# Edge counting inside layer 0's query and output projections, through a ring of one-hot tiles, with the attention's feature rows formed pair by pair

**Profiler page.** One profiled execution on the slowest core, in us unless ns is written; L12 is line 12 of the kernel. 1 busy time (PEld: TensorE's weight loads), 2 busy tenths in 40 slices (PEclk: granted clock), 3 DMA queues, 4 the chain that ended last, 5 costly groups with the idle time before them and its releaser, 6 DMA issues.

```text
span 1931.8 us, 24018 instructions
## 1 busy us (share of the span) xinstructions
PE 1793.4 (93%) x7984; PEld 1091.3 (56%) x7985; DVE 720.4 (37%) x1790; ACT 391.6 (20%) x1030; POOL 130.2 (7%) x170
## 2 busy tenths in 40 slices
PE   7999999988999986899988999999999999599995
PEld 4556566433333344566657855555588579465563
DVE  4211322498988887211116211151111124522121
ACT  2341220043112222111013321000211211222121
POOL 0000000000000000111124000000000000022221
PEclk9999999999999998899998999999999999799898
DMA  6003100000001013355546101010010022545575
GB/s 191 1 1 118 57 0 1 31 1 1 32 32 45 30 38 147 131 191 189 191 148 175 39 27 49 0 49 1 1 49 1 0 82 87 210 125 138 163 190 134
DMA packets 53755, 149.56 MB, mean 77 GB/s; under 512 B 9394, under 2 KB 20038, under 8 KB 53157
## 3 DMA queue, kind: packets, MB, share of 16 engines
q1 hardware_dynamic: 34101, 88.97, 13.2%
q0 software_dynamic: 12032, 37.59, 7.7%
q10 hardware_dynamic: 7536, 21.85, 3.2%
HBM read 117.92 MB, written 37.83 MB: 81 GB/s over the span
## 4 chain that ended last, share of the span: by engine, by line
PE 80%; DVE 10%; DMA 4%; issue 3%; DVEq 2%; ACT 0%; POOL 0%; ACTq 0%; SPq 0%; POOLq 0%
PE PS L686 24%; PE PS L1005 10%; PE PS L696 8%; PE PS L1115 5%; PE PS L1135 4%; PE PS L759 4%; PE PS L1087 4%; DVE WRA L1760 4%; PE PS L1073 4%; PE PS L1046 4%; PE PS L914 2%; DMA WS<-in_fW 2%; PE PS L923 2%; PE PS L830 2%; DVE WRB L1760 2%
## 5 line engine op out<-in xcount | busy, mean ns | idle before, releaser
L686 PE MATMUL PS<-WS,XT 128*125 128x384 f32 x960 | 312.4, 487 | 1.4 <-issue 1.4
L686 PEld LDWEIGHTS PS<-WS,XT 128*125 128x125 f32 x960 | 179.9, 188 | 128.9 <-issue 2.6
L1005 PE MATMUL PS<-WS,XGT 128*128 x600 | 199.6, 490 | 0.0
L1005 PEld LDWEIGHTS PS<-WS,XGT 128*128 128x128 f32 x600 | 113.1, 192 | 74.5 <-issue 2.2
L696 PE MATMUL PS<-XT,WS 128*128 128x416 f32 (+1 forms) x432 | 151.2, 512 | 0.0
L1760 DVE SCALAR_TENSOR_TENSOR WRA<-RB,U,AT 125x500 f32<-125x500 f32 (+1 forms) x240 | 140.0, 646 | 3.9 <-ACT AT L1243 1.1
L1894 DVE TENSOR_TENSOR YS<-PS,EBB 128x768 f32<-128x768 f32 x48 | 46.0, 957 | 246.1 <-PE PS L1005 191.5
L696 PEld LDWEIGHTS PS<-XT,WS 128*128 128x128 f32 x432 | 81.6, 189 | 69.2 <-issue 69.2
L1115 PE MATMUL PS<-WS,XGT 128*128 x288 | 104.5, 516 | 10.3 <-DMA WS<-in_fW 9.2
L914 PE MATMUL PS<-WRA,F 125*64 125x500 f32 (+1 forms) x480 | 100.9, 539 | 10.7 <-DVE WRA L1760 10.1
L579 POOL DMA_INDIRECT XG<-xn_rows,IDX x53 | 52.1, 983 | 759.4 <-DVEq L1855 642.8
(11 more groups left out here) (310 smaller groups left out, 2051.1 us busy)
## 6 DMA issues: line engine op xcount, KB each, us to landing
WS<-in_ewT SPq DMA_DIRECT2D x8, 2304.0 KB, 10.6
WS<-in_fW SPq DMA_DIRECT2D x16, 1152.0 KB, 8.3
WS<-in_w SPq DMA_DIRECT2D x5, 2304.0 KB, 10.3
expert_rows<-YS ACTq DMA_DIRECT2D x25, 384.0 KB, 2.3
xn_rows<-XN ACTq DMA_DIRECT2D x20, 336.0 KB
RB<-expert_rows SPq DMA_DIRECT2D x12, 488.3 KB
WS<-in_wp SPq DMA_DIRECT2D x2, 2304.0 KB, 11.9
WS<-in_W SPq DMA_DIRECT2D x2, 2304.0 KB, 8.1
```

Source lines behind the costliest of these rows:

```text
L686: last = nc.tensor.matmul(ps[0:T, 0:HC], lhsT[:, k, t * T:(t + 1) * T], w[:, k, b * HC:(b + 1) * HC], start=(k == 0), stop=(k == KC - 1))
L1005: last = nc.tensor.matmul(PS[:, 4 + 2 * a + b, 0:HC], XGT[:, a, k, :], WS[:, bass.ds(slot, 1), k * C + b * HC:k * C + (b + 1) * HC].rearra ...
```

**Starting point.**

| what | value |
|---|---|
| time, median of 3 runs | 1943.1 us (1936.69 to 1950.57) |
| the profiled execution's own time | 1933.66 us |
| span of the profiled execution | 1931.8 us |
| mean granted clock of TensorE | 0.966 |
| PE matmul, busy | 1793.4 us (93%) |
| DVE, busy | 720.4 us (37%) |
| ACT, busy | 391.6 us (20%) |

**Reference program.**

```python
# mix: the linear attention's q, its output and the output projection
q = jax.nn.elu(q) + 1.0
k = jax.nn.elu(k) + 1.0
attn = jnp.einsum('bhnd,bhmd->bhnm', q, k)
attn = attn / jnp.sum(attn, axis=-1, keepdims=True)
out = jnp.einsum('bhnm,bhmd->bhnd', attn, v)
...
out = out @ w_proj + b_proj
# gnn: 20000 edges (src, dst), 12 heads of 64
ft = jnp.einsum('nhd,od->nho', hv, W)
e = jax.nn.leaky_relu(a1[src] + a2[dst], negative_slope=NEG_SLOPE)
m = jax.ops.segment_max(e, dst, num_segments=n)
w = jnp.exp(e - m[dst])
denom = jax.ops.segment_sum(w, dst, num_segments=n)
alpha = w / jnp.maximum(denom[dst], 1e-16)
msg = alpha[:, :, None] * ft[src]
agg = jax.ops.segment_sum(msg, dst, num_segments=n)
out = jax.nn.relu((agg + res).reshape(n, H * DOUT))
```

**Change tried.** The 25 spans are taken out of their own stage. Spans 0 to 12 are counted behind chunks 1 to 13 of the query projection's 18, the other 12 between the steps of the output projection. VectorE puts its tiles into a ring of four turns of three pairs, addressed by a register; the two engines share the ring's counters. Two of the eight PSUM banks are set aside for the spans, and the projections go round the other six. The one-hot tiles lie in weight slots: in the slot of the output weights for the first 13 spans, so that its load now waits for them, and in the query weights' slot after that. Feature rows are formed by pairs of heads: pair 0 at the end of the output projection, pair u + 1 within attention unit u. The bias is added to X, and the table's values are read, during the layer norm and key/value stage.

```diff
-WB = 4
+WB = 2
 SLOTS = 3
+RING = 4
 TURNS = -(-ET // SLOTS)
 TBITS = 1024
 ETP = TURNS * SLOTS
 WSLOTS = 6
+QSPANS = {r: r - 1 for r in range(1, 14)}
+WQ = len(QSPANS)
+TILE_SPANS = [[WQ + t + (t > 3) + (t > 6)] + ([WQ + t + (t > 3) + 1] if t in (3, 6) else []) for t in range(NT)]
+assert [w for t in TILE_SPANS for w in t] == list(range(WQ, NW))
+FILLS = [(p, t0, nt) for p in range(NP) for t0, nt in ((0, 4), (4, 4), (8, 2))]
+FILL_AT = {1: 0, 4: 1, 6: 2}
...
+        self.owner, self.at, self.bank, self.banks = [], {}, [], 8
     def add(self, name, owners):
         self.at[name] = len(self.owner)
-        self.owner += owners
+        for o in owners:
+            self.bank.append(len(self.owner) % self.banks)
+            self.owner.append(o)
+    def last_in(self, b, m):
+        return max((k for k in range(m) if self.bank[k] == b), default=None)
...
+    j.banks = 8 - WB
...
+    cursor[0] = top - XNB * C * 4 - 8192
+    TQ = [sb("TQ_0", [P, 2, 418])]
+    cursor[0] = top - XNB * C * 4 - 8192
+    OHSB = sb("OHSB", [T, RING, SLOTS, P], BF16)
+    assert cursor[0] <= top - XNB * C * 4 - 4096
+    cursor[0] = top - XNB * C * 4 + N * 4 + 24
+    TQ += [sb("TQ_1", [P, 2, 418])]
+    cursor[0] = top - XNB * C * 4
     LO = sb("LO", [T, 3, C])
-    LD = sb("LD", [T, 2, 2 * 3 * 2])
-    assert cursor[0] <= at_base + NT * N * 4
+    cursor[0] = base + KC * C * 4
+    OHKA = sb("OHKA", [T, RING, SLOTS, KW], BF16)
+    OHSA = sb("OHSA", [T, RING, SLOTS, P], BF16)
+    assert cursor[0] <= small
+    cursor[0] = base + 4000
+    OHKB = sb("OHKB", [T, RING, SLOTS, KW], BF16)
+    assert cursor[0] <= base + KC * C * 4
     cursor[0] = base
...
+    RBS = [sb("RB_0", [T, 2, DMAX])]
     cursor[0] = rb_base = base + 5024 + 4 * 2 * DMAX * 4 + 2 * DMAX * 4 + 4 * P * 4 + 64
-    RBS = [sb("RB_0", [T, 2, DMAX])]
+    RBS += [sb("RB_1", [T, 2, DMAX])]
...
-        for u in (2, 3):
-            unit_left(u - 2)
-            load(u)
+        unit_left(0)
+        load(2)
         for n, (w, b) in enumerate(((rwT, rb), (fgT, fbg))):
             sp.dma_start(RWS[:, n], w.rearrange("(k p) e -> p k e", p=P)).then_inc(small_in, 16)
             sp.dma_start(RBI[:, n], b.partition_broadcast(T)).then_inc(small_in, 16)
         spare = 2 * N // P * P
         sp.dma_start(y_d[spare:, :], x[0:ET_MAX * P - spare, :]).then_inc(y_cleared, 16)
+        unit_left(1)
+        sp.wait_ge(at_ready, WQ)
+        load(3)
         rows_d = y_d[0:R_ROWS, :].rearrange("r c -> (r c)")[0:H * N].rearrange("(h n) -> h n", n=N)
         sp.wait_ge(r_out, 16)
-        sp.wait_ge(iota_done, 1)
         for u, (c, p) in enumerate(UNITS):
             t0, nt = DCH[c]
+            if u < 2:
+                unit_left(2 + u)
...
+            if t == 5:
+                pe.wait_ge(table_ready, 1)
+            for v in range(t - 5, NW, NT - 5) if t >= 5 else ():
+                turns_of[v] = nc.tensor.value_load(table[0:1, 1, v:v + 1], min_val=2, max_val=TURNS)
...
+        def span_counted(w):
+            ps = PS[:, 8 - WB + w % WB, 0:KW]
+            OHS, OHK = (OHSA, OHKA) if w < WQ else (OHSB, OHKB)
+            def counted(first):
+                formed = nc.tensor.snap(formed_r, min_val=0, max_val=2 * SLOTS * TURNS * NW)
+                ring = nc.tensor.snap(ring_r, min_val=0, max_val=RING - 1)
+                for k in range(SLOTS):
+                    pe.wait_ge(oh_ready, formed + 2 * k + 2)
+                    nc.tensor.matmul(ps, OHS[:, bass.ds(ring, 1), k, :].rearrange("p a c -> p (a c)"),
+                                     OHK[:, bass.ds(ring, 1), k, :].rearrange("p a c -> p (a c)"),
+                                     start=(first and k == 0), stop=True, skip_group_check=True).then_inc(oh_free, 1)
+                nc.tensor.reg_alu(formed_r, formed_r, 2 * SLOTS, ALU.add)
+                nc.tensor.reg_alu(ring_r, ring_r, 1, ALU.add)
+                nc.tensor.reg_alu(ring_r, ring_r, RING - 1, ALU.bitwise_and)
+            if w >= WB:
+                pe.wait_ge(at_ready, w - WB + 1)
+            counted(True)
+            with nc.tensor.Fori(1, turns_of[w]):
+                counted(False)
+            nc.tensor.matmul(ps[:, 0:16], zeros, zeros[:, 0:16], start=False, stop=True,
+                             skip_group_check=True).then_inc(acc_done, 1)
...
+                if 3 * q + c in QSPANS:
+                    span_counted(QSPANS[3 * q + c])
...
-        def projected(t):
+        def projected(t, b):
             pe.wait_ge(act_emptied, J.emptied("act", J.at[f"lint{t}"] + 1))
-            rows(J.at[f"proj0_{t}"], QT, w, t)
+            ps = begin(J.at[f"proj0_{t}"] + b)
+            for k in range(KC):
+                last = nc.tensor.matmul(ps[0:T, 0:HC], QT[:, k, t * T:(t + 1) * T], w[:, k, b * HC:(b + 1) * HC],
+                                        start=(k == 0), stop=(k == KC - 1))
+            last.then_inc(pe_filled, 1)
         linear(0)
         linear(1)
...
             turned_rows(t)
             if t + 2 < NT:
                 linear(t + 2)
+            span_counted(TILE_SPANS[t][0])
             if t:
-                projected(t - 1)
-        projected(NT - 1)
-        pe.wait_ge(iota_done, 1)
+                projected(t - 1, 0)
+                for v in TILE_SPANS[t][1:]:
+                    span_counted(v)
+                projected(t - 1, 1)
+        def features(f, b):
+            p, t0, nt = FILLS[f]
+            for i in range(nt):
+                last = nc.tensor.matmul(PS[0:T, b, i * P:(i + 1) * P], XT[:, p, (t0 + i) * T:(t0 + i + 1) * T], WBD[:, 0:P],
+                                        start=True, stop=True)
+            last.then_inc(tr_filled, 1)
+        projected(NT - 1, 0)
+        pe.wait_ge(wbd_ready, 64)
+        pe.wait_ge(at_ready, NW)
+        for f in range(2):
+            features(f, 6 + f)
+        projected(NT - 1, 1)
         m = J.at[f"proj0_{NT - 1}"] + 1
         pe.wait_ge(act_emptied, J.emptied("act", m))
         pe.wait_ge(dve_emptied, J.emptied("dve", m))
-        pe.wait_ge(wbd_ready, 64)
...
-        pe.wait_ge(tr_emptied, len(TRR))
+        features(2, 5)
...
+                if u < NP and s in (0, 4, 8):
+                    pe.wait_ge(tr_emptied, 3 * u + s // 4 + 1)
...
+                if u + 1 < NP and s in FILL_AT:
+                    f = 3 * (u + 1) + FILL_AT[s]
+                    pe.wait_ge(tr_emptied, f)
+                    features(f, 7)
...
+        def counts_out(w):
+            act.wait_ge(acc_done, w + 1)
+            nc.scalar.activation(AT[:, :, w * WD:(w + 1) * WD], PS[0:T, 8 - WB + w % WB, 0:KW].rearrange("p (d s) -> p s d", s=NT),
+                                 ACT.Copy).then_inc(at_ready, 1)
...
+            if r in QSPANS:
+                counts_out(QSPANS[r])
...
...
+            for w in TILE_SPANS[t]:
+                counts_out(w)
+        def feature_rows(f, b):
+            p, t0, nt = FILLS[f]
+            act.wait_ge(tr_filled, f + 1)
+            for i in range(nt):
+                for j in range(2):
+                    h = 2 * p + j
+                    nc.scalar.activation(F[:, t0 + i, h, 0:D], PS[0:T, b, i * P + j * D:i * P + (j + 1) * D], ACT.Copy,
+                                         scale=P2[:, t0 + i, h:h + 1])
             nc.scalar.drain().then_inc(tr_emptied, 1)
-        act.wait_ge(iota_done, 1)
+        full(J.at[f"proj0_{NT - 1}"] + 1)
         nc.scalar.activation(F[:, :, :, D:D + 1], P2.unsqueeze(3), ACT.Copy).then_inc(f_ready, 1)
-        for w in range(NW):
-            if w < len(TRR):
-                empty_round(w)
-            act.wait_ge(acc_done, w + 1)
-            nc.scalar.activation(AT[:, :, w * WD:(w + 1) * WD], PS[0:T, w % WB, 0:KW].rearrange("p (d s) -> p s d", s=NT),
-                                 ACT.Copy).then_inc(at_ready, 1)
+        for f in range(3):
+            feature_rows(f, (6, 7, 5)[f])
+        for f in range(3, 6):
+            feature_rows(f, 7)
...
+            if u + 2 < NP:
+                for f in range(3 * (u + 2), 3 * (u + 3)):
+                    feature_rows(f, 7)
...
+            if t == 4:
+                dve.wait_ge(mix_bias, 16)
+            if t >= 4:
+                for w in range(t - 4, NW, NT - 4):
+                    window[w] = nc.vector.value_load(table[0:1, 2, w:w + 1], min_val=2 * TBITS, max_val=(TURNS + 1) * TBITS - 1)
+                for n in ([t - 4, t] if t < 8 else [t]):
+                    V.tensor_tensor(X[:, n, :], X[:, n, :], BB, ALU.add)
...
+        tile_r, end_r, done_r, ring_r = (nc.vector.alloc_register(r) for r in ("tile_r", "end_r", "done_r", "ring_r"))
+        nc.vector.reg_mov(done_r, 0)
+        nc.vector.reg_mov(ring_r, 0)
+        V.drain().then_inc(oh_free, RING * SLOTS)
+        def hot_rows(w):
+            OHS, OHK = (OHSA, OHKA) if w < WQ else (OHSB, OHKB)
+            nc.vector.reg_alu(tile_r, window[w], TBITS - 1, ALU.bitwise_and)
+            nc.vector.reg_alu(end_r, window[w], (1 << 20) - TBITS, ALU.bitwise_and)
```

(123 more changed lines are left out.)

9 lines of the change are left out of this document (removed).

**Forecast.** TensorE's waiting for VectorE was taken to bound the 105 us counting stage; less 53 counting, 3 closing, 8 loop turns, 4 ahead of the attention and 5 within it, 32 us are gained: 1943 to 1911 us, range 1893 to 1936.

**Effect.** Change in run time: -0.47%.

With the change the kernel takes 1934.08 us (median of 8 runs, 1925.79 to 1937.58) against 1941.79 us before (8 runs, 1936.5 to 1950.57). The ratio is 0.9953, 95% interval 0.9934 to 0.9973 (it is estimated from all the runs and is not exactly the quotient of the medians): faster by half a per cent, where 1911 us was forecast with 1893 to 1936 us as the range. The median lies inside the range; the gain of 7.7 us is a quarter of the 32 us forecast.

What follows compares the result with a forecast made beforehand.

Steps and rivals of the forecast that it cites:

- 32 us forecast: Whole kernel: predicted gain, 105 - 53 - 3 - 8 - 4 - 5 us, from 1943 to 1911 us.
- 53 + 3 + 8 for the counting: Moved spans, TensorE's share: 53 us for 207 counting matmuls, 3 for 25 closing matmuls, 8 for 69 loop turns.
- The late load of the output weights: Output projection: in the slower rival, this load leaves a gap of 5 us.
- the rival in which every turn of the loop costs 1 us more: Span loop: addressing, bank waits and evictions add 69 us; kernel near 1985 us; slower by over 1% had chance 0.07.
- 5 us for the features in the attention: Attention units: 5 us counted of 12.7 us of feature matmuls, because VectorE's multiplies lead the chain there.
- the remaining 12.7 us of feature matmuls: Attention units: the rest of 15 us for 60 feature matmuls, falling where VectorE's multiplies lead the chain.
- the whole stage of 105 us: Counting stage, 371 to 476 us: all 105 us taken as removed, before the costs that stay are subtracted.
- 9 us for the features later: Feature work after the move: about 4 us ahead of the attention and 5 us counted inside its units.
- 37 us forecast: Attention's start: how much earlier it was to begin, from 105 us less 53, 3, 8 and 4.
- 0.26 us a pair: Counting matmuls in the spans: three took 0.77 us where tiles were waiting, so 207 take about 53 us.
- the 8 us for the turns: Span loop: the forecaster's own estimate of 8 us for 69 loop turns with register addresses.
- the upper end, 1936 us: Whole kernel: top of the range, reached with a third of the rival's cost of 1 us more per turn.

**Why the prediction was wrong.**

**The main cause of the outcome.** Counting in the projections moved the attention 28.9 us forward, and forming the feature rows inside the attention units gave 17.1 us of it back. With counting in the projections but the features up front the units went back to 16.5 us from 19.8, and the attention took 275.1 us instead of 292.6, about as before (275.5); with the features alone moved the kernel was slower than before, 1957.47 against 1941.12 us (ratio 1.0079).

**What was right.** The counting stage was paced by VectorE and TensorE's idle time in it could be had: 102.6 us between the output projection and the attention are gone, and 69.0 us (46.3 and 22.7) have come into the projections, where about 66 were forecast (53 + 3 + 8 for the counting and 2 for two feature groups). The late load of the output weights left no gap, and the rival in which every turn of the loop costs 1 us more did not come.

**The step that failed: 5 us for the features in the attention.** It was argued that the remaining 12.7 us of feature matmuls fall in units where VectorE's multiplies lead the chain of waits, so that most of it would be hidden. Measured were 17.1 us of lengthening. That is 12.1 of the 20.2 us by which the lead at the end of the attention, 11.8 us, fell short of 32 us; the other 8.1 are in the attention's start. The multiplies lead that chain by line only: they hold 40.6% of it, and TensorE's five lines together 44.3%. Nor does a chain say that the engine it passes over has slack; it names the one that was passed through. Rows of before that were not used show the slack (window, then TensorE's waits from 476 to 600 us: total, times, longest):

```profile
483.00:541.00 58.00, 57.28 (x358) 19.44 (x352) 51.89 (x84) 9.55 (x32) 0.00 (x0) 1.00 0.09 32
```

```profile
PE PS L914 <- DVE WRA L1760: 5.4, 7, 2.2
PE PS L914 <- DVE WRB L1760: 0.5, 2, 0.2
```

TensorE was 57.3 of 58 us busy, and it had waited 5.9 us in all for the multiplies in seven and a half units, under 1 us a unit. With every feature matmul of the attention done twice each unit grew by a further 2.2 us, which is the price of ten such matmuls on a full TensorE. Of the 3.3 us by which a unit grew, 2.8 us pass, by the start times of TensorE's matmuls, while it is at the feature matmuls, and the unit's own matmuls took 0.5 us longer, 14.2 instead of 13.7 us. Some 0.35 us of that comes with ScalarE scaling the finished unit behind the new copies: with that order turned, VectorE's four waits of 2.9 us vanished, the unit's own matmuls took 13.9 us and the units shrank from 19.8 to 19.4 us. The last 0.2 us was not isolated.

**The features were also booked as a cost that leaves the stage.** The sum took the whole stage of 105 us off and charged 9 us for the features later. In the stage they had cost next to nothing: with 50 of the 60 taken out and the counting left in place, the attention began 0.3 us earlier (at a granted clock of 0.93 in the stage instead of 0.99, which can hide about 1 us). The change turns free work into paid work, about 17 us in the attention and 2 us ahead of it.

**The attention's start: 37 us forecast, 28.9 measured.** 4.7 us are lost ahead of the query projection, 2.5 us of them in a stop inside the key/value sums for which the trace names no releaser; it stays open. The first 5.5 us of the projection then ran at the lower clock. The other part is the first span of 50 destinations, priced like the rest at 0.26 us a pair. It has 33 pairs of tiles, and only three were ready when TensorE came to it, because VectorE, working in program order, had begun them 2.1 us before. So it ran at VectorE's pace of 1.79 us a turn of three pairs, 18.3 us where 33 pairs by the forecast are 8.5 us and 11 turns add about 1.3. The ring's twelve places were never all in use. The clock fell during this span, and the next chunk of the projection took 6.1 us instead of about 4.3. With the spans counted two chunks of the projection later, the fall began 9.5 us later. The Trainium skill ("TensorE: Matmul & The Clock Gate", "What's actually happening") puts it that "the default state is throttled, and activity releases the throttle"; the trace agrees, with a granted clock of 0.50 while TensorE was fed by VectorE and of 1.00 in the same time before, when it was full. Being fed by VectorE is not enough for a fall: the counting stage of before, with the feature matmuls between its spans, kept 0.99 over its 105 us. The lower clock cost two chunks some 4.7 us (2.9 and 1.8 over 4.3 each).

With that and the first span taken off the 46.3 us, 23.3 us are left for the other twelve spans of the query projection and their 102 pairs, 0.23 us a pair with closing matmuls and loop turns in it. The forecast's 53, 3 and 8 us come to 0.31 us a pair; the 8 us for the turns was an estimate that no row stood behind, and no run prices a turn of TensorE alone. So for these spans the ring did better than was forecast, and the sum of 66 us came near 69 because that and the dear first span nearly cancel, which is luck. It is luck as well that the median lies inside the range: the upper end, 1936 us, was set by dearer loop turns, not by the attention or by the clock. An outcome within 1% had been given a chance of 0.23.

**What is not settled.** At the end of the attention the lead is 11.8 us, in the medians 7.7 us. The stretches behind it hold the same code and differed by up to 14 us between profiled executions, so the runs do not tell whether some of the lead is lost there by the change or by chance.

**What to carry to other kernels.**

Before work is moved into a stage, take the slack from how long each engine waited in it, not from who leads the chain: here the chain ran as much through VectorE, busy 52 of 58 us, as through TensorE, busy 57 of 58, and TensorE had less than 1 us a unit to spare. Work that stands in the shadow of a slow stage can be free there, as the feature rows all but were; when the stage is dissolved, every such piece needs a new place, and its full time belongs in the sum. A ring bridges a burst only by what was put into it before the burst begins: count the tiles that are ready when the consumer arrives, here 3 for a span of 33, before adding places. Whether an earlier start of VectorE, which had stood idle for 6.2 us just before, would have shortened that span was not tried.

**What the runs showed that was not expected.**

- The granted clock fell to 0.50 for 17 us, beginning inside one long span counted at VectorE's pace, in a projection that in the kernel before had held 1.00 over the same time, and with the spans moved two chunks later the fall came 9.5 us later. A span in the same place costs more than its matmuls: the chunk after it ran slowly too.
- With the ring, VectorE lost 0.44 us more at the end of each turn of three pairs (0.94 us between pairs instead of 0.50), and a turn went from 1.35 to 1.79 us. Where TensorE has other work this is hidden; in the first span, of 33 pairs, it is not.
- The ring of twelve places held at most ten finished pairs in the whole profiled execution, and one at a time through most of the longest span.
- Taking 100 ScalarE copies and 50 feature matmuls out of a stage paced by VectorE ended it 0.3 us earlier, while the granted clock there fell from 0.99 to 0.93.
